# Relative attention: the shifted position scores of four heads side by side, value by value, on their way through memory

## The chip, the core and the metric

The kernel runs on one core of a Trainium2 chip. The metric is the device time of one execution in microseconds (us). The core has five engines that run their own instruction lists and meet at semaphores: TensorE (PE, with its weight loads as PEld), VectorE (DVE), ScalarE (ACT), GpSimd (POOL) and SyncE (SP), which here only issues transfers (DMAs). 16 DMA engines carry the transfers. Data lies in the on-chip memory (SBUF, 128 partitions), in PSUM, where TensorE writes, and in device memory.

## The reference, cut to what matters

The program is a decoder of two layers over an input of 32 x 128 x 128 numbers. The change touches one of its six parts, the relative attention of the second layer, 16 heads of 8 numbers each over 128 positions:

```python
def _relative_shift(x):
    b, h, s, _ = x.shape
    x = jnp.pad(x, ((0, 0), (0, 0), (0, 0), (1, 0)))
    x = x.reshape(b, h, s + 1, s)
    return x[:, :, 1:, :].reshape(b, h, s, s)
...
content_score = jnp.einsum('bhsp,bhtp->bhst', q + u, k)
pos_score = jnp.einsum('bhsp,htp->bhst', q + v, pos)
pos_score = _relative_shift(pos_score)
score = (content_score + pos_score) / jnp.sqrt(jnp.float32(P))
weights = jax.nn.softmax(score, axis=-1)
out = jnp.einsum('bhst,bhtp->bhsp', weights, val)
```

For each batch row and head, a 128 x 128 matrix of position scores gets a column of zeros on its left; its 128 x 129 numbers are then read as 129 rows of 128, and the first of these rows is dropped.

## The kernel before, in words

The parts of the decoder follow one another, with all 32 batches in each part before the next part begins. In the relative attention a batch's 16 heads are worked on in R = 4 rounds of PT = 4 heads, so there are 128 rounds. A round goes through these steps:

1. TensorE makes the position scores of the four heads (`position_product`, L2413) in a PSUM bank of 128 x 512 numbers.
2. ScalarE copies the bank to `pos_rows` in SBUF (`save_rows`, L1876), where each head's row has a place for one more number, zero, at its front. GpSimd writes these zeros once, ahead of the part.
3. SP writes the rows to the tensor `skew` in device memory (`write_rows`, L776). In each partition these are four runs of 129 numbers, 516 bytes each, one for each head.
4. SP reads them back to `pos_score` in SBUF, beginning 128 numbers later and in rows of 128 numbers (`read_shifted`, L786): this is the shift. In each partition these are four runs of 512 bytes.
5. TensorE makes the content scores of the round (`score_product`, L2417). VectorE adds both and takes each row's maximum, one head at a time (`add_max`, L1413: an addition of 128 numbers from PSUM and 128 from `pos_score`, four of them in a round, and behind each a short instruction that reads out the maximum), and then subtracts the maximum from all four heads at once (`take_max`, L1419).
6. TensorE turns the result (`turn_less`, L2459), ScalarE takes the exponential (`exps_turned`, L1891), TensorE multiplies with the values (`weigh_values`, L664), and once for each batch the output is divided, turned, projected and added to the input.

Each engine's list is written by hand in the function `body`, so the order of the work is fixed. Steps 1 to 4 run one to two batches ahead of step 5. `pos_rows`, `pos_score` and `skew` have two places each, for batches of even and odd number. SP issues in the order of `shift_positions`: a write, then a read of an earlier round, and so on. A write waits for ScalarE's copy (L773) and a read waits for its own write to have landed (L781), and what stands behind a waiting issue in SP's list waits with it.

After this part the memory of `pos_rows` serves again, as flat rows for the late weights and for the experts (`late_rows`, `rows_space`).

Of the kernel before, what the change touches and what calls it, by code (L numbers as in the profile page):

```python
# [5 lines left out]
F32 = mybir.dt.float32  # L6
# [3 lines left out]
ACT = mybir.ActivationFunctionType  # L10
AX = mybir.AxisListType

NB, S, D = 32, 128, 128
H, HD = 16, 8
R, PT = 4, 4
GW = 32
LN_EPS = 1e-5
RMS_EPS = 1.1920929e-07
# [24 lines left out]
def wait(eng, sem, count):  # L43

    if isinstance(count, int) and count <= 0:
        return
    eng.wait_ge(sem, count)  # L47
# [46 lines left out]
def decoder(nc, t, out):  # L94
    with ExitStack() as ctx:
        def sb(name, shape, dt=F32):
            return ctx.enter_context(nc.sbuf_tensor(name, shape, dt))
# [33 lines left out]
        kT = sb("kT", [128, 2, H // 2, S], BF16)  # L131
        values = sb("values", [S, 4, H, GW])
        outT = sb("outT", [128, R // 2, S])
        by_pairs = values[:, :, :, :].rearrange("s a (m e) g -> s a m (e g)", e=2).rearrange("s a m (x w) -> s a m x w", w=HD)
        SLOT_STEP = (GW + GW // 2) // HD

# [43 lines left out]
        kstack = sb("kstack", [128, 4, KEYS], BF16)  # L180
        v8 = sb("v8", [S, 4, 3, GW])

# [23 lines left out]
        Q, K = 1, 2  # L206
        shift_row = sb("shift_row", [S, D])
        posT = sb("posT", [128, H // 2, S], BF16)
        pos_rows = sb("pos_rows", [S, 2, H, S + 1])
        pos_score = sb("pos_score", [S, 2, H, S])  # L210
        summed = sb("summed", [S, 2, PT, S])
        topmost = sb("topmost", [S, 2, PT])
        skew = [nc.dram_tensor(f"skew{i}", (H, S * (S + 1)), F32, kind="Internal").ap() for i in range(2)]

        stats4 = sb("stats4", [S, 4, 6])
        meanvar4 = sb("meanvar4", [S, 2, 4, 2])
# [43 lines left out]
        parts3 = sb("parts3", [S, 4, 128], BF16)  # L260
        combineT = sb("combineT", [128, 2, 4, S], BF16)

        rows_space = pos_rows[:, :, :, :].rearrange("s a h k -> s (a h k)")
        silu = rows_space[:, 0:1024].rearrange("m (a t) -> m a t", a=2)
        hidden_a = rows_space[:, 1024:2048].rearrange("m (a t) -> m a t", a=2)
        gated = rows_space[:, 2048:2560]
# [54 lines left out]
        P = Phase()  # L321
# [83 lines left out]
                     key_rest[:, :], w_qx[:, :], w_cx[:, :], causal4[:, :, :].rearrange("s p k -> s (p k)").bitcast(F32),  # L405
                     w_kvx[:, :, :, :].rearrange("d a b h -> d (a b h)")]
        dead_places = [rows[:, i * D:(i + 1) * D] for rows, n in zip(dead_rows, (4, 4, 3, 3, 2, 8, 8, 1, 1, 1, 1, 2, 1)) for i in range(n)]
        late_rows = pos_rows[:, :, :, :].rearrange("s a h k -> s (a h k)")
        assert len(dead_places) == EARLY - 2 * NB

        def matrix(chunk, j):
# [240 lines left out]
        def out_rows(q, r, p):  # L652

            return q.out_bank[p * GW:(p + 1) * GW, (r // 2) * S:(r // 2 + 1) * S]

# [45 lines left out]
        def _(sp):  # L701
# [66 lines left out]

            def write_rows(n, par, r):

                heads = slice(r * PT, (r + 1) * PT)
                wait(sp, P.es, n * R + r + 1)
                sp.sem_inc(k0.carry, 1)  # L773
                wait(sp, P.placed[r], 16 * (n - 1))
                sp.sem_inc(k0.carry, 1)
                sp.dma_start(skew[par][heads].rearrange("h (i c) -> i h c", i=S), pos_rows[:, par, heads, :]).then_inc(P.skewed[r], 16)  # L776

            def read_shifted(n, par, r):
                heads = slice(r * PT, (r + 1) * PT)
                wait(sp, P.skewed[r], 16 * (n + 1))  # L780
                sp.sem_inc(k0.carry, 1)  # L781
                wait(sp, P.placed[r], 16 * n)
                sp.sem_inc(k0.carry, 1)
                wait(sp, P.add, (n - 2) * R + r + 1)
                sp.sem_inc(k0.carry, 1)
                sp.dma_start(pos_score[:, par, heads, :], skew[par][heads, S:S * (S + 1)].rearrange("h (i j) -> i h j", i=S))\  # L786
                  .then_inc(P.placed[r], 16)

            def shift_positions(n, four, left):
# [25 lines left out]
            for i in range(4):  # L815
                first, last = BACK[i]
# [9 lines left out]
        def _(pool):  # L826
# [21 lines left out]
            for half in range(2):  # L848
                ones_at = half * GW // 2 + HD
                last = pool.memset(values[:, :, half:H:2, ones_at:ones_at + 1], 1.0)  # L850
# [4 lines left out]
            for half in range(2):  # L855
                ones_at = half * GW // 2 + HD
                last = pool.memset(v8[:, :, half, ones_at:ones_at + 1], 1.0)
# [3 lines left out]
                pool.wait_ge(k0.kvzero, 3 + half)  # L861
                pool.memset(v8[half * STACK:(half + 1) * STACK, :, 2, ones_at:ones_at + 1], 1.0).then_inc(k0.kvzero, 1)
            pool.wait_ge(k0.kvzero, 5)
            pool.memset(pos_rows[:, :, :, 0:1], 0.0).then_inc(P.zeroed, 1)

            def rms_rsqrt(n, par):

# [159 lines left out]
        def _(dve):  # L1027
# [366 lines left out]
            def relative_attention():  # L1394
                def parts_of(n):

                    for which in (Q, K):
                        wait(dve, P.split, splits(n, which) + 1)
                        other_parts(dve, which, operand_slots(which), P.split, splits(n, which) + 1)

                def norm(n):
                    ln_stats(dve, P, n, n)
                    ln_apply(dve, P, n, n)

                def add_max(n, par, r):

                    wait(dve, P.s, n * R + r + 1)
                    wait(dve, P.placed[r], 16 * (n + 1))
                    wait(dve, P.pT_ps, n * R + r - 1)
                    wait(dve, P.less, n * R + r - 1)  # L1410
                    dve.sem_inc(k0.carry, 1)
                    for p in range(PT):
                        last = dve.tensor_tensor_reduce(summed[:, r % 2, p, :], P.score_bank[r % 2][:, p, :], pos_score[:, par, r * PT + p, :],  # L1413
                                                        1.0, -3.0e38, ALU.add, ALU.max, topmost[:, r % 2, p:p + 1])
                    last.then_inc(P.add, 1)

                def take_max(n, r):
                    wait(dve, P.add, n * R + r + 1)
                    dve.tensor_tensor(summed[:, r % 2, :, :], summed[:, r % 2, :, :],  # L1419
                                      topmost[:, r % 2, :].unsqueeze(2).broadcast_to([S, PT, S]), ALU.subtract).then_inc(P.less, 1)  # L1420

                def body(b, par, left):
                    later = not isinstance(b, int) or b > 0
                    take_max(b, 1)
                    if left >= 4:
                        ln_stats(dve, P, b + 4, b + 4)
                    if left == 3:
                        stats_in_tail(dve, 0)
                        stats_in_tail(dve, 1)
                    if left == 2:  # L1430
                        stats_in_tail(dve, 2)
                        stats_in_tail(dve, 3)
                    if left == 1:
                        stats_in_tail(dve, 4)
                    if later:
                        normalise(dve, P, b - 1)
                    add_max(b, par, 2)
                    take_max(b, 2)
                    add_max(b, par, 3)
                    take_max(b, 3)  # L1440
                    if left >= 1:
                        add_max(b + 1, 1 - par, 0)
                        take_max(b + 1, 0)
                        add_max(b + 1, 1 - par, 1)
                    if left == 1:
                        stats_in_tail(dve, 5)
                        stats_in_tail(dve, 6)
                    if later:
                        residual_y(dve, P, b - 1)
                    if left >= 4:  # L1450
                        ln_apply(dve, P, b + 4, b + 4)

                dve.wait_ge(ld.f, LOADS_F)
                dve.wait_ge(F.zeroed, 2)
                dve.tensor_copy(spreadb[0:3 * EX, :, :], spread[:, :, :]).then_inc(F.cast, 1)
                dve.memset(masked[:, :, EX:EX + PADS], -2.0).then_inc(F.pads, 1)
                residual_h(0, 0)
                residual_h(1, 1)
                dve.wait_ge(C.x, 1)
                norm(0)  # L1460
                residual_h(2, 0)
                residual_h(3, 1)
                norm(1)
                parts_of(0)
                residual_h(4, 0)
                residual_h(5, 1)
                norm(2)
                residual_h(6, 0)
                residual_h(7, 1)
                norm(3)  # L1470
                dve.wait_ge(C.x, NB // 4)
                add_max(0, 0, 0)
                take_max(0, 0)
                add_max(0, 0, 1)
                body_pairs(dve, body, tail=2)
                normalise(dve, P, NB - 1)
                residual_y(dve, P, NB - 1)
# [164 lines left out]
        def _(act):  # L1642
# [229 lines left out]
            def relative_attention():  # L1872
                def save_rows(n, par, r):
                    wait(act, P.e, n * R + r + 1)
                    wait(act, P.skewed[r], 16 * (n - 1))
                    act.activation(pos_rows[:, par, r * PT:(r + 1) * PT, 1:S + 1],  # L1876
                                   P.pos_bank.rearrange("s (p k) -> s p k", p=PT), ACT.Copy).then_inc(P.es, 1)

                def stage(n, four):

# [844 lines left out]
```

## Time and profile before

| | |
|---|---|
| time, median of 3 runs (lowest to highest) | 1290.56 us (1289.91 to 1293.02) |
| the profiled execution: its own time | 1304.98 us |
| its span from first to last instruction | 1303.2 us |
| mean granted clock of TensorE, share of full speed | 0.950 |
| first and last addition of the position scores (L1413) | 726.8 and 1029.9 us from the span's start |
| transfers through `skew` | 128 writes of 258.0 KB, 128 reads of 256.0 KB |

The profile is one execution, and its times are microseconds from the span's start. Busy time is the time in which an engine works on instructions; a row of waits names the instruction that waited, what ended the wait, the total, how many times it happened, and the longest. The DMA share is the mean busy share of the 16 DMA engines; it can read slightly over 1.

### The profile page before, as it was taken

How to read it: one execution, taken by the hardware profiler on the slowest of the kernel's cores; microseconds unless marked ns; L12 is line 12 of the kernel's file. 1: busy time of each engine (PE TensorE's matmuls, PEld its weight loads, DVE VectorE, ACT ScalarE, POOL GpSimd, SP SyncE). 2: the span in 40 equal slices, each digit the busy share in tenths (PEclk: the TensorE clock that was granted, in tenths of full speed). 3: DMA queues.
4: the chain of work that ended last, by engine and by line, in shares of the span. 5: the costliest groups of instructions: out<-in, count | busy, mean ns of one | idle time of the engine just before them, and what ended most of it. 6: DMA issues, size and time to landing. Idle time of an engine off the chain costs nothing. (4 is left out here: it accounts for less than half of the span.)

```text
span 1303.2 us, 39728 instructions
## 1 busy us (share of the span) xinstructions
PE 1061.3 (81%) x11977; PEld 700.4 (54%) x11993; DVE 940.5 (72%) x3566; ACT 806.8 (62%) x1649; POOL 528.3 (41%) x739
## 2 busy tenths in 40 slices
PE   3788888856887888885997788888887759999998
PEld 2455555533444444442884556565555546666665
DVE  3699999835776767674663688988888647777764
ACT  2699999944777777773333777787776422433331
POOL 6899999812222222220101456565656700000000
PEclk9899999986999999997998899999999768999999
DMA  7200000001000000000220899999998440000000
GB/s 195 60 11 11 8 10 6 3 20 48 2 2 0 0 0 0 0 1 27 60 61 13 205 217 226 233 229 225 221 232 214 117 130 1 17 9 8 8 9 17
DMA packets 175422, 93.03 MB, mean 71 GB/s; under 512 B 9386, under 2 KB 173492, under 8 KB 175076
## 3 DMA queue, kind: packets, MB, share of 16 engines
q1 hardware_dynamic: 174276, 91.44, 29.3%
q8 instruction: 46, 0.75, 0.3%
q10 hardware_dynamic: 1056, 0.48, 0.1%
q14 instruction: 44, 0.36, 0.1%
HBM read 53.88 MB, written 38.01 MB: 71 GB/s over the span
## 5 line engine op out<-in xcount | busy, mean ns | idle before, releaser
L569 PE MATMUL psum<-identb,stacks 128*128 128x128 bf16 x1800 | 138.4, 224 | 46.6 <-DVE stacks L1218 12.9
L871 POOL TENSOR_TENSOR rr<-ms_eps,minus_half 128x32 f32<-128x32 f32 x31 | 168.5, 5436 | 12.8 <-DVE ms_eps L1072 12.3
L1208 DVE TENSOR_REDUCE rowmax<-psum 128x4 f32<-128x768 f32 x128 | 123.1, 962 | 57.4 <-PE psum L2215 57.4
L569 PEld LDWEIGHTS psum<-identb,stacks 128*128 128x128 bf16 x1800 | 111.4, 100 | 79.6 <-issue 36.5
L1413 DVE CUSTOM_DVE_ANT_0 summed<-psum,pos_score 128x128 f32<-128x128 f32 x512 | 118.1, 286 | 32.5 <-PE psum L2417 15.2
L2005 ACT ACTIVATE pos_rows<-psum 128x512 f32<-128x512 f32 x72 | 43.0, 597 | 139.1 <-PE psum L2601 133.7
L385 POOL TENSOR_TENSOR rstd<-vareps,minus_half 128x4 f32 (+1 forms) x16 | 16.8, 1051 | 254.4 <-DVE vareps L376 230.8
L2459 PE MATMUL psum<-consts,summed 128*128 128x128 f32 x512 | 85.1, 291 | 42.6 <-DVE summed L1419 40.8
L1891 ACT ACTIVATE probsT<-psum 128x512 f32<-128x512 f32 x128 | 76.5, 598 | 58.5 <-PE psum L664 38.6
L1419 DVE TENSOR_TENSOR summed<-summed,topmost 128x512 f32<-128x512 f32 x128 | 95.5, 746 | 3.4
L926 POOL TENSOR_TENSOR rest<-staged,stacks 128x128 f32<-128x128 f32 x32 | 13.7, 428 | 207.6 <-ACT stacks L552 207.6
L2459 PEld LDWEIGHTS psum<-consts,summed 128*128 128x128 f32 x512 | 60.3, 147 | 67.0 <-DVE summed L1419 53.7
L2625 PEld LDWEIGHTS psum<-w_down,pos_rows 128*128 128x128 f32 x576 | 75.1, 194 | 36.0 <-issue 24.6
L1111 DVE TENSOR_REDUCE rowmax<-psum 128x4 f32<-128x512 f32 x128 | 87.2, 685 | 7.2 <-PE psum L2084 6.7
L664 PE MATMUL psum<-probsT,values 128*32 128x128 f32 x2048 | 85.5, 284 | 6.4 <-ACT probsT L1692 4.2
L1782 ACT ACTIVATE probsT<-psum 128x512 f32<-128x512 f32 x128 | 69.5, 599 | 23.5 <-PE psum L2228 23.5
L2625 PE MATMUL psum<-w_down,pos_rows 128*128 128x128 f32 x576 | 78.3, 280 | 2.7 <-DVE pos_rows L1598 2.0
L1876 ACT ACTIVATE pos_rows<-psum 128x512 f32<-128x512 f32 x128 | 76.9, 601 | 2.8 <-PE psum L2413 2.6
L2607 PE MATMUL psum<-summed,w_up 128*128 128x512 f32 x144 | 76.5, 613 | 0.0
L2601 PE MATMUL psum<-summed,w_up 128*128 128x512 f32 x144 | 75.5, 606 | 0.4
L1692 ACT ACTIVATE probsT<-psum 128x512 f32<-128x512 f32 x128 | 70.5, 615 | 7.2 <-PE psum L2096 7.1
L536 POOL CAST stacks<-staged 128x384 bf16<-128x384 f32 x62 | 35.9, 579 | 90.5 <-ACT staged L1883 74.8
(332 smaller groups left out, 2804.2 us busy)
## 6 DMA issues: line engine op xcount, KB each, us to landing
skew<-pos_rows SPq DMA_DIRECT2D x128, 258.0 KB, 5.3
pos_score<-skew SPq DMA_DIRECT2D x128, 256.0 KB, 4.7
ctxT<-in_ctx_dram SPq DMA_DIRECT2D x1, 2048.0 KB, 8.3
yT<-in_ctx_dram SPq DMA_DIRECT2D x32, 64.0 KB, 1.9
ctxT<-in_ctx_dram SPq DMA_DIRECT2D x32, 64.0 KB, 1.9
out_dram<-X SPq DMA_DIRECT2D x8, 256.0 KB, 2.3
hidden<-in_x_dram SPq DMA_DIRECT2D x27, 64.0 KB, 1.8
pos_rows<-in_ctx_dram SPq DMA_DIRECT2D x25, 64.0 KB, 1.9
```

The lines of the kernel that those rows point to most:

```text
L569: last = pe.transpose(turned[:, t, :], stacks[:, which, 2 * t:2 * t + 2, :].rearrange("s h k -> s (h k)"), identb[:, :])
L664: last = pe.matmul(out_rows(q, r, p), v, probsT[:, r % 2, p, :], start=(r % 2 == 0), stop=(r % 2 == 1), skip_group_check=True)
L871: pool.tensor_tensor(out=rr[:, par, :], in0=ms_eps[:, :], in1=minus_half[:, :], op=ALU.pow).then_inc(A.rr, 1)
L1111: dve.tensor_reduce(rowmax[:, par, first:first + 2 * PT - 1:2], A.max_bank[r % 2].rearrange("s (p k) -> s p k", p=PT), AX.X, ALU.max, nega ...
L1208: dve.tensor_reduce(rowmax[:, par, PT * r:PT * r + PT].rearrange("s (h b) -> s b h", b=2), B.max_space, AX.X, ALU.max, negate=True).then_i ...
L1413: last = dve.tensor_tensor_reduce(summed[:, r % 2, p, :], P.score_bank[r % 2][:, p, :], pos_score[:, par, r * PT + p, :], 1.0, -3.0e38, AL ...
L1419: dve.tensor_tensor(summed[:, r % 2, :, :], summed[:, r % 2, :, :], topmost[:, r % 2, :].unsqueeze(2).broadcast_to([S, PT, S]), ALU.subtra ...
L1876: act.activation(pos_rows[:, par, r * PT:(r + 1) * PT, 1:S + 1], P.pos_bank.rearrange("s (p k) -> s p k", p=PT), ACT.Copy).then_inc(P.es, 1)
L1891: act.activation(probsT[:, r % 2, :, :].rearrange("k p s -> k (p s)"), P.prob_bank[r % 2], ACT.Exp).then_inc(P.p, 1)
L2459: last = pe.transpose(P.prob_bank[r % 2][:, p * S:(p + 1) * S], summed[:, r % 2, p, :], ident)
L2607: pe.matmul(F.h3_bank[par], w_up3[:, k, :], x, start=True, stop=True).then_inc(F.h3, 1)
L2625: last = pe.matmul(F.y_bank[:, b * D:(b + 1) * D], hidden_a[:, par, b * S:(b + 1) * S], w_down[:, k, :], start=(k == 0 and b == 0), stop=( ...
```

## The change

A constant `SIDE = 4` is added. The four heads of a round no longer lie one behind another in a row but side by side: the first number of each of the four heads, then the second number of each, and so on. `pos_rows` goes from [128, 2, 16, 129] to [128, 2, 4, 129, 4], `pos_score` from [128, 2, 16, 128] to [128, 2, 4, 128, 4], and `skew` accordingly. The shift is then one of 4 x 128 numbers for all four heads at once, and each transfer has one run in each partition: 2064 bytes where there were four of 516, and 2048 bytes where there were four of 512. The bytes are the same. ScalarE's copy still reads its bank in order and writes each head's numbers 16 bytes apart. VectorE's addition reads each head's numbers 16 bytes apart. No instruction is added, removed or moved on any engine; the rows for the late weights and the experts keep their places.

```diff
+SIDE = 4
...
-        pos_rows = sb("pos_rows", [S, 2, H, S + 1])
-        pos_score = sb("pos_score", [S, 2, H, S])
+        pos_rows = sb("pos_rows", [S, 2, H // SIDE, S + 1, SIDE])
+        pos_score = sb("pos_score", [S, 2, H // SIDE, S, SIDE])
...
-        skew = [nc.dram_tensor(f"skew{i}", (H, S * (S + 1)), F32, kind="Internal").ap() for i in range(2)]
+        skew = [nc.dram_tensor(f"skew{i}", (H // SIDE, S * (S + 1) * SIDE), F32, kind="Internal").ap() for i in range(2)]
...
             def write_rows(n, par, r):
-                heads = slice(r * PT, (r + 1) * PT)
+                heads = slice(r * PT // SIDE, (r + 1) * PT // SIDE)
...
-                sp.dma_start(skew[par][heads].rearrange("h (i c) -> i h c", i=S), pos_rows[:, par, heads, :]).then_inc(P.skewed[r], 16)
+                sp.dma_start(skew[par][heads].rearrange("h (i c) -> i h c", i=S), pos_rows[:, par, heads, :, :].rearrange("s h k e -> s h (k e)"))\
+                  .then_inc(P.skewed[r], 16)
...
             def read_shifted(n, par, r):
-                heads = slice(r * PT, (r + 1) * PT)
+                heads = slice(r * PT // SIDE, (r + 1) * PT // SIDE)
...
-                sp.dma_start(pos_score[:, par, heads, :], skew[par][heads, S:S * (S + 1)].rearrange("h (i j) -> i h j", i=S))\
+                sp.dma_start(pos_score[:, par, heads, :, :].rearrange("s h k e -> s h (k e)"),
+                             skew[par][heads, S * SIDE:S * (S + 1) * SIDE].rearrange("h (i j) -> i h j", i=S))\
...
-            pool.memset(pos_rows[:, :, :, 0:1], 0.0).then_inc(P.zeroed, 1)
+            pool.memset(pos_rows[:, :, :, 0:1, :], 0.0).then_inc(P.zeroed, 1)
...
-                        last = dve.tensor_tensor_reduce(summed[:, r % 2, p, :], P.score_bank[r % 2][:, p, :], pos_score[:, par, r * PT + p, :],
+                        last = dve.tensor_tensor_reduce(summed[:, r % 2, p, :], P.score_bank[r % 2][:, p, :], pos_score[:, par, (r * PT + p) // SIDE, :, p % SIDE],
...
-                    act.activation(pos_rows[:, par, r * PT:(r + 1) * PT, 1:S + 1],
-                                   P.pos_bank.rearrange("s (p k) -> s p k", p=PT), ACT.Copy).then_inc(P.es, 1)
+                    beside = pos_rows[:, par, r * PT // SIDE:(r + 1) * PT // SIDE, 1:S + 1, :].rearrange("s h k e -> s h e k")
+                    act.activation(beside, P.pos_bank.rearrange("s (h e k) -> s h e k", e=SIDE, k=S), ACT.Copy).then_inc(P.es, 1)
```

The routing step of the experts, which the prediction draws on, is untouched. It works on small tiles of VectorE (L1509): `top` is [128, 4, 4, 2, 2], and a pair's larger values, `hi`, take up 2 of each 4 numbers in it.

```python
member = scores4[:, :, :].rearrange("s k (g i j) -> s (k g) i j", g=4, i=2)
tt(hi, member[:, :, :, 0], member[:, :, :, 1], ALU.max),      # top<-scores
tt(best1, hi[:, :, 0], hi[:, :, 1], ALU.max),                 # best<-top
tt(hi[:, :, 0], lo[:, :, 0], lo[:, :, 1], ALU.max),           # top<-top
tt(best2, best2, hi[:, :, 0], ALU.max),                       # best<-best,top
tt(gscore.rearrange("s k g -> s (k g)"), best1, best2, ALU.add),   # group_score<-best
```

## Rows read from the trace of the kernel before

**Rows 1.** The page: span, busy time, share and instructions of each engine.
```profile
span 1303.2 us, 39728 instructions
PE 1061.3 (81%) x11977; PEld 700.4 (54%) x11993; DVE 940.5 (72%) x3566; ACT 806.8 (62%) x1649; POOL 528.3 (41%) x739
```

**Rows 2.** The page: DMA share in 40 slices of 32.6 us, in tenths.
```profile
DMA  7200000001000000000220899999998440000000
```

**Rows 3.** Busy time by stretch: the steady part of the relative attention.
```profile
780.00:980.00 200.00, 167.07 (x2276) 117.52 (x2279) 175.13 (x951) 157.96 (x324) 120.64 (x217) 1.00 1.02 228
```
The columns are the stretch, its length, busy time (and instructions) of PE, PEld, DVE, ACT and POOL, TensorE's granted clock, DMA share, GB/s.

**Rows 4.** VectorE's groups by line, 780 to 980 us.
```profile
L1413 DVE CUSTOM_DVE_ANT_0 summed<-psum,pos_score 128x128 f32<-128x128 f32 x348 | 80.2, 286 | 19.8 <-PE psum L2417 8.6 <-DMA pos_score<-skew 5.1 <-PE psum L2459 3.0
L1419 DVE TENSOR_TENSOR summed<-summed,topmost 128x512 f32<-128x512 f32 x87 | 65.4, 752 | 2.3
```

**Rows 5.** VectorE in order of time: one round's four additions and what follows.
```profile
840.84 0.28 DVE L1413 CUSTOM_DVE_ANT_0 summed<-psum,pos_score 128x128 f32<-128x128 f32 x1
...
841.48 0.28 DVE L1413 CUSTOM_DVE_ANT_0 summed<-psum,pos_score 128x128 f32<-128x128 f32 x1
...
841.69 0.28 DVE L605 TENSOR_TENSOR X<-X,psum 128x128 f32 x1
```

**Rows 6.** Waits of VectorE, 780 to 980 us: total, times, longest.
```profile
DVE summed L1413 <- PE psum L2417: 8.6, 19, 0.5
DVE summed L1413 <- DMA pos_score<-skew: 5.1, 11, 1.0
DVE summed L1413 <- PE psum L2459: 3.0, 4, 0.8
```

**Rows 7.** Waits of SP's list, 780 to 980 us.
```profile
SPq L773 <- ACT pos_rows L1876: 45.9, 59, 1.6
SPq L781 <- DMA skew<-pos_rows: 41.4, 53, 1.8
```

**Rows 8.** DMA issues: count, KB each, median us from issue to landing.
```profile
skew<-pos_rows SPq DMA_DIRECT2D x128, 258.0 KB, 5.3
pos_score<-skew SPq DMA_DIRECT2D x128, 256.0 KB, 4.7
```

**Rows 9.** Busy time by stretch: loads with runs of 2 to 8 KB (columns of Rows 3).
```profile
1061.00:1064.00 3.00, 0.00 (x0) 0.00 (x0) 2.70 (x12) 0.00 (x0) 0.56 (x1) 0.50 0.98 341
```

**Rows 10.** The routing step on VectorE (L1509): duration in ns, minimum/median/maximum.
```profile
L1509 DVE TENSOR_TENSOR top<-scores x16: 183/192/195, 1070.3 to 1256.0; 128x32 f32<-128x32 f32 x16
L1509 DVE TENSOR_TENSOR best<-top x16: 185/186/188, 1070.7 to 1256.4; 128x16 f32<-128x16 f32 x16
...
L1509 DVE TENSOR_TENSOR top<-top x8: 189/191/191, 1071.2 to 1256.6; 128x16 f32<-128x16 f32 x8
L1509 DVE TENSOR_TENSOR best<-best,top x8: 186/186/189, 1071.4 to 1256.9; 128x16 f32<-128x16 f32 x8
L1509 DVE TENSOR_TENSOR group_score<-best x8: 174/174/176, 1071.6 to 1257.1; 128x16 f32<-128x16 f32 x8
L1509 DVE TENSOR_TENSOR group_gt<-group_score x8: 224/224/226, 1071.8 to 1257.3; 128x64 f32<-128x64 f32 x8
```

**Rows 11.** ScalarE's groups by line, 780 to 980 us.
```profile
L1876 ACT ACTIVATE pos_rows<-psum 128x512 f32<-128x512 f32 x86 | 51.7, 601 | 0.0
L576 ACT ACTIVATE kT<-psum 128x1024 bf16<-128x1024 bf16 x22 | 22.4, 1017 | 0.0
```

**Rows 12.** VectorE's casts to bf16: 16 numbers 128 bytes apart, 64 in runs.
```profile
L1216 DVE CAST stacks<-rowmax x32: 203/204/207, 306.8 to 593.5; 128x16 bf16<-128x16 f32 x32
...
L1584 DVE CAST parts<-combine x8: 195/195/195, 1077.5 to 1272.6; 128x64 bf16<-128x64 f32 x8
```

**Rows 13.** Busy time by stretch, where TensorE's granted clock falls (columns of Rows 3).
```profile
760.00:770.00 10.00, 6.76 (x93) 4.89 (x94) 6.55 (x36) 5.95 (x14) 5.73 (x10) 0.99 0.99 215
770.00:780.00 10.00, 9.68 (x110) 6.54 (x108) 8.83 (x46) 7.85 (x16) 5.23 (x10) 0.84 0.79 198
```

More of the change, by code:

```diff
@@ L261, in decoder @@
         combineT = sb("combineT", [128, 2, 4, S], BF16)
-        rows_space = pos_rows[:, :, :, :].rearrange("s a h k -> s (a h k)")
+        rows_space = pos_rows[:, :, :, :, :].rearrange("s a h k e -> s (a h k e)")
         silu = rows_space[:, 0:1024].rearrange("m (a t) -> m a t", a=2)
@@ L407, in decoder @@
         dead_places = [rows[:, i * D:(i + 1) * D] for rows, n in zip(dead_rows, (4, 4, 3, 3, 2, 8, 8, 1, 1, 1, 1, 2, 1)) for i in range(n)]
-        late_rows = pos_rows[:, :, :, :].rearrange("s a h k -> s (a h k)")
+        late_rows = rows_space
         assert len(dead_places) == EARLY - 2 * NB
```

## The prediction, made before the changed kernel ran

> **What bounds the kernel now.** I read the page first. Over the whole span TensorE is the busiest engine [rows 1], but that is a mean over six parts. The slices of DMA share show where the change lies: the relative attention is the one long stretch in which the DMA engines are full [rows 2]. So I took the steady part of it alone, 780 to 980 us [rows 3]. The reader is to see two resources close together there: the DMA engines with a share of 1.02 at 228 GB/s, and VectorE busy 175.13 of 200 us. ScalarE has 157.96, TensorE 167.07 at full clock.
>
> Which of the two sets the pace is told by the waits. There are 348 additions in the stretch [rows 4], so 87 rounds of 200/87 = 2.30 us. Of each, VectorE works 2.013 us and idles 0.286. Of its idle time only 5.1 us in 200 ended with a landing of `pos_score`; 11.6 us ended with TensorE [rows 6]. SP's list waits 45.9 us for ScalarE's rows and 41.4 us for writes to land [rows 7], so transfers are not piling up in front of it: they take long (5.3 and 4.7 us [rows 8]) but begin early enough. The DMA engines are full and yet nearly hidden; VectorE is the bound, with little room under it.
>
> **What the change does to the transfers.** The bytes stay and the runs become four times as long. The nearest row with long runs is a stretch of loads with runs of 2 to 8 KB: 341 GB/s at a share of 0.98 [rows 9], against 228 at 1.02. A round's 514 KB, some 526,000 bytes, need 2.30 us of full engines at 228 GB/s and would need some 1.5 us at 341. So the transfers should land sooner and their share fall. What that can give is what VectorE waits for them, 5.1/87 = 0.06 us a round, and at the very most its whole idle time, 0.286 us. SP issues as many transfers as before, behind the same waits; nothing there costs more.
>
> **What it does to VectorE's additions.** Each addition now reads `pos_score` in steps of 16 bytes. The trace of before has such reads, in the routing step [rows 10]. `group_score<-best` reads two operands of 16 numbers that lie together and takes 174 ns. `best<-best,top` reads one of them in steps of 16 bytes and takes 186; `best<-top`, both, 186. The length costs (224 - 174)/48 = 1.04 ns a number, from the tile of 64. `top<-scores` with 32 numbers in steps of 8 bytes takes 192, which is 174 + 16 x 1.04 = 191: a step of 8 bytes costs nothing, one of 16 costs 12 ns on 16 numbers.
>
> How does this grow to 128? Three readings give the bounds. If it is one amount for each instruction: 12 ns. If it grows with the length: 12/16 x 128 = 96 ns. If the rate halves, and the first few numbers of a short tile are covered: 128 x 1.04 = 133 ns. That 32 numbers fall on the line through 16 and 64 says that the shape of an operand costs nothing by itself, and three different instructions with the step pay (186, 186, 191): this speaks for a price by number. I take 115 ns, the middle of the last two.
>
> Four additions in a round follow each other at 0.21 us, 0.85 us in all (840.84 to 841.69 [rows 5]); a start comes well before the instruction ahead has ended, and I take the whole price into that distance, since it is the stream of numbers that becomes longer. So 4 x 0.115 = 0.46 us of work a round. No other work of VectorE covers it: it is the engine at the bound.
>
> **What comes back.** With 0.46 us more in each round, all that VectorE waits for has more time. The DMA part, 0.06 us, goes. Of the 11.6/87 = 0.13 us for TensorE I take half as gone, since a content score must only be there when the additions and the subtraction of the round before are through, and these get longer. That leaves 0.286 - 0.125 = 0.16 us of idle time.
>
> **ScalarE's copy.** It writes in steps of 16 bytes. The nearest rows: `top<-top` writes so as well as reading so, 191 against 186, so 5 ns on 16 numbers, 0.16 us on 512. Below: nothing. Above: a halved rate, at (1017 - 601)/512 = 0.81 ns a number [rows 11], 0.42 us. ScalarE works 157.96/87 = 1.82 us a round, so 2.24 at most, under VectorE's 2.013 + 0.46 = 2.47. I take it as covered. Without that cover it would cost up to the same 0.42 us. The copy stands one batch ahead of its use, and the sooner landing takes up what it loses.
>
> **The sum.** A round goes from 2.30 to 2.47 + 0.16 = 2.63 us, so +0.335 us, and 128 rounds give +43 us. The profiled execution took 1304.98 us around its span of 1303.2 and would go to 1348; the median of the runs shown, 1290.56, is 14 us lower, and the change of 43 us is put on it: **1333.5 us**. This kernel's measurement can tell about 0.3%, 4 us, from no change.
>
> **Rivals.**
>
> *The additions pay little, and the transfers give something (the other side).* The place is `add_max`, the price 12 ns or less an addition, 0.05 us a round. If 0.06 to 0.2 us of the idle time go with the full DMA engines, the round falls by 0.01 to 0.15 us, and 128 rounds by 1 to 19 us, so 1272 to 1290, and near 1280 at the middle. It decides below 0.125/4 = 31 ns an addition. For it: the DMA engines are full, so other waits may hide theirs. Against it: 12 ns are there already with 16 numbers. The Trainium skill's page "SBUF — State Buffer", section "Door 1: The DMA port swizzle (why `[64,N]` ≈ `[32,N]`)", has both sides of this: "need ≥2 hits per line to absorb SRAM access latency", on lines of 16 bytes, which would make each of the 128 reads pay, and "how far you can stride for free depends on dtype: 4 fp32", by which a step of four fp32 would still be free. By the second reading this rival would hold; the row of `best<-best,top` in this trace (186 against 174) goes with the first. Faster 0.10, within 0.3% 0.04.
>
> *ScalarE or TensorE becomes the bound as well.* Casts on VectorE that write 16 bf16 numbers 128 bytes apart take 204 ns where 64 in runs take 195 [rows 12], so by 1.04 ns a number they pay (204 - 145)/16 = 3.7 ns a number; 512 of those would be 1.9 us, a round of 3.7 us, and 180 us more than now. Against it: `top<-top`, with fp32 and the same step as here, pays 0.3. For TensorE: after a stretch in which it was busy 6.76 of 10 us the granted clock fell to 0.84, and it then needed 9.68 of 10 us [rows 13]; 0.84 is a mean over the two levels, 2.4 and 1.2 GHz. The change gives TensorE longer pauses; whether the clock then falls more often, no row tells. If it did, its share of VectorE's waits could grow from 0.13 to some 0.35 us a round, 28 us more, about 1362. Together 0.16, most of it the clock.
>
> *The transfers do not get faster.* If the long runs were cut up again or ran on fewer engines, a round would keep its 0.06 us of waiting: 1341. It lies inside the forecast's range.
>
> **The range.** The forecast's own bounds: 96 ns and an idle time that shrinks to 0.06 us give 2.013 + 0.384 + 0.06 = 2.46, +20 us, 1311. 133 ns and the whole idle time kept give 2.013 + 0.532 + 0.286 = 2.83, +68 us, 1359. The forecast holds 0.70. For 8 in 10 I go up to 1370, which takes in most of the clock's case, and down to 1300, a price of about 70 ns. Below lie the 0.14 of the first rival, above the far end of the second. Slower by over 0.3%: 0.70 + 0.16 = 0.86.
>
> **What the profile after would show.** Additions (L1413 of before) of 380 to 420 ns instead of 286, and starts 0.31 to 0.35 us apart. A DMA share near 0.6 in the steady part, with landings of 3 to 4 us. Waits of VectorE for `pos_score` gone. VectorE busy over 0.92 of the steady part. ScalarE's copy between 0.60 and 1.03 us. All other parts unchanged. The prediction is wrong if the additions keep their 286 ns, if the copy goes past 1.03 us and ScalarE's busy time passes VectorE's, or if the granted clock in the steady part leaves 1.00 for long.

## The result, and the profile after

| | before | changed |
|---|---|---|
| time, median of 4 runs (lowest to highest) | 1291.79 us (1289.91 to 1295.54) | 1328.83 us (1327.44 to 1329.06) |
| profiled execution, its span | 1303.2 us | 1327.1 us |
| mean granted clock | 0.950 | 0.951 |

The ratio is 1.0276, 95% interval 1.0258 to 1.0295: the change made the kernel 37 us slower. It lies in the relative attention: from the first to the last addition of the profile it is 303.1 us before and 331.1 after, 28 us more. What follows the last addition is 273.3 us before and 270.1 after. So the two profiled executions are 24 us apart, and the timed ones 37: the profiled execution of the kernel before, 1304.98 us, was 13 us slower than its median, and no profile shows where these 13 us lie.

First the page of the changed kernel, DMA share in 40 slices, and the DMA issues. The stretch of nines of [rows 2] has become one of sixes, and landings went from 5.3 and 4.7 us [rows 8] to 2.8 and 3.0, a little under the 3 to 4 us forecast. How much of this is due to the long runs shows below, in `short_runs_stepped_add`.

```profile
DMA  7200000001000000001212666666666440000000
...
skew<-pos_rows SPq DMA_DIRECT2D x128, 258.0 KB, 2.8
pos_score<-skew SPq DMA_DIRECT2D x128, 256.0 KB, 3.0
```

Then the steady part by stretch, with the columns of [rows 3], and its groups on VectorE and ScalarE, which answer to [rows 4, 11].

```profile
780.00:980.00 200.00, 163.21 (x2057) 112.07 (x2055) 187.98 (x870) 175.64 (x296) 106.63 (x196) 0.97 0.67 208
...
L1416 DVE CUSTOM_DVE_ANT_0 summed<-psum,pos_score 128x128 f32<-128x128 f32 x316 | 102.2, 379 | 7.3 <-PE psum L2420 3.7 <-issue 1.9
L1880 ACT ACTIVATE pos_rows<-psum 128x512 f32<-128x512 f32 x79 | 88.7, 1122 | 0.2
L1422 DVE TENSOR_TENSOR summed<-summed,topmost 128x512 f32<-128x512 f32 x80 | 60.4, 755 | 2.1
```

VectorE's work rose from 175 to 188 us in 200, while it got through fewer additions, 316 where there were 348. One addition takes 379 ns instead of 286, and the subtraction (L1422) what it took. ScalarE's copy went from 601 to 1122 ns. Of VectorE's idle time no row names a landing any more.

One round's four additions in order of time, against [rows 5]: they start 0.30 us apart, where it was 0.21.

```profile
841.27 0.38 DVE L1416 CUSTOM_DVE_ANT_0 summed<-psum,pos_score 128x128 f32<-128x128 f32 x1
...
841.58 0.37 DVE L1416 CUSTOM_DVE_ANT_0 summed<-psum,pos_score 128x128 f32<-128x128 f32 x1
...
841.88 0.37 DVE L1416 CUSTOM_DVE_ANT_0 summed<-psum,pos_score 128x128 f32<-128x128 f32 x1
```

The length of a round (the work on four heads) is read below as the distance from the first addition of the 21st round to that of the 101st, over 80: before (960.18 - 774.51)/80 = 2.32 us, changed (978.32 - 775.45)/80 = 2.54 us. VectorE's work in a round is its busy time in 780 to 980 us, times this length, over 200: 2.03 us before, 2.38 after. The rest, 0.29 and 0.15 us, is idle.

### The profile page after: what moved, and what is told of

It reads as the page before. It is cut to its first block and busy times, and to the rows that moved or that the text cites. A ratio compares the mean times of both kernels' runs of the same rounds, so it can differ in the third digit from the quotient of the medians.

```text
span 1327.1 us, 39728 instructions
## 1 busy us (share of the span) xinstructions
PE 1069.4 (81%) x11977; PEld 703.2 (53%) x11993; DVE 984.8 (74%) x3566; ACT 857.7 (65%) x1649; POOL 523.8 (39%) x739
## 5 line engine op out<-in xcount | busy, mean ns | idle before, releaser
L1416 DVE CUSTOM_DVE_ANT_0 summed<-psum,pos_score 128x128 f32<-128x128 f32 x512 | 165.2, 379 | 16.9 <-PE psum L2420 11.3
L1880 ACT ACTIVATE pos_rows<-psum 128x512 f32<-128x512 f32 x128 | 142.9, 1116 | 3.8 <-PE psum L2416 3.3
L2008 ACT ACTIVATE pos_rows<-psum 128x512 f32<-128x512 f32 x72 | 43.0, 597 | 136.7 <-PE psum L2604 131.3
L2462 PE MATMUL psum<-consts,summed 128*128 128x128 f32 x512 | 88.5, 299 | 50.3 <-DVE summed L1422 48.3
L1422 DVE TENSOR_TENSOR summed<-summed,topmost 128x512 f32<-128x512 f32 x128 | 95.9, 749 | 3.3
```

What stands on the lines that cost most here:

```text
L1880: act.activation(beside, P.pos_bank.rearrange("s (h e k) -> s h e k", e=SIDE, k=S), ACT.Copy).then_inc(P.es, 1)
L2462: last = pe.transpose(P.prob_bank[r % 2][:, p * S:(p + 1) * S], summed[:, r % 2, p, :], ident)
```

## The experiments

Three theories were set against each other. The first: VectorE sets the pace, the step of its reads is the loss, the rest is covered. The second: ScalarE's longer copy is the loss, or a good part of it. The third: the long runs are worth nothing that shows. The kernels with `flat` or `stepped` in their names change the order in which numbers are read or written, for the time alone; `side2`, `side2_again`, `side2_swap`, `swap_copy` and `after_again` compute everything.

| kernel | runs | stepped add | stepped copy | median us | ratio to before (95%) | round | VectorE works | idle |
|---|---|---|---|---|---|---|---|---|
| before | 4 x 516 bytes | no | no | 1289.24 to 1298.84 | 1 | 2.32 | 2.03 | 0.29 |
| `flat_both` | 2064 | no | no | 1291.03 | 0.9947 (0.9924 to 0.9970) | 2.26 | 2.05 | 0.21 |
| `flat_add` | 2064 | no | yes | 1308.07 | 1.0081 (1.0054 to 1.0109) | 2.37 | 2.02 | 0.35 |
| `flat_copy` | 2064 | yes | no | 1325.42 | 1.0213 (1.0174 to 1.0251) | 2.55 | 2.38 | 0.17 |
| changed, `after_again` | 2064 | yes | yes | 1326.08 | 1.0274 (1.0249 to 1.0299) | 2.54 | 2.37 | 0.17 |
| `swap_copy` | 2064 | yes | on the read side | 1325.12 | 1.0272 (1.0240 to 1.0304) | 2.54 | 2.37 | 0.17 |
| `short_runs_stepped_add` | 4 x 516 | yes | no | 1327.53 | 1.0284 (1.0259 to 1.0309) | 2.56 | 2.41 | 0.15 |
| `short_runs_stepped_copy` | 4 x 516 | no | yes | 1306.60 | 1.0122 (1.0098 to 1.0147) | 2.38 | 2.03 | 0.35 |
| `side2` | 2 x 1032 | 8 bytes | 8 bytes | 1291.03 | 0.9939 (0.9919 to 0.9959) | 2.26 | 2.05 | 0.21 |

The kernels ran in three groups. In them the kernel before had medians of 1298.84 us (`flat_both`, `flat_add`, `flat_copy`, `side2`), 1289.24 us (the next four) and 1296.88 us (the last three below); so kernels of different groups are compared by more than their ratios.

**One part undone at a time.**

```diff
 flat_add, flat_both:
-  pos_score[:, par, (r * PT + p) // SIDE, :, p % SIDE]
+  pos_score[:, par, r, :, :].rearrange("s k e -> s (k e)")[:, p * S:(p + 1) * S]
 flat_copy, flat_both:
-  act.activation(beside, P.pos_bank.rearrange("s (h e k) -> s h e k", e=SIDE, k=S), ACT.Copy)
+  act.activation(pos_rows[:, par, r, 1:S + 1, :].rearrange("s k e -> s (k e)"), P.pos_bank, ACT.Copy)
```

Expected of `flat_add`: 

> One part undone: the addition reads 128 neighbouring numbers of pos_score again (so it adds numbers of mixed heads, and the output is not the reference's); long runs and ScalarE's stepped copy stay. Theory 1 (the step of the addition's reads is the loss): additions back at 286 ns with starts 0.21 us apart, VectorE busy about 2.01 us a round, 512 x 93 ns = 48 us of its work gone, time 1280 to 1292. Theory 2 (ScalarE's copy, 1.12 us instead of 0.60, holds up the chain): the time stays above 1310. Theory 3 (long runs give nothing that shows): 1292 or a little above, because the copy is then the only thing that is left.

Expected of `flat_copy`: 

> The other part undone: ScalarE copies 512 neighbouring numbers to 512 neighbouring places (so the heads' numbers come in another order, and the output is not the reference's); long runs and the addition's stepped reads stay. Theory 1: the copy goes back to about 600 ns, the additions stay at 379, and the time stays within 4 us of the changed kernel, 1324 to 1330, since VectorE has 2.38 of 2.53 us a round. Theory 2: 15 us or more come back, below 1315.

Expected of `flat_both`: 

> Both steps undone, the long runs alone (the heads' numbers come in another order on both sides, and the output is not the reference's). What the transfers by themselves are worth: if VectorE's idle time of 0.286 us a round came down to the 0.15 us that it has in the changed kernel, 128 rounds give 17 us, time about 1275. Theory 3, that the waits shrank only because the additions became longer: 1285 to 1292. DMA share: about 0.75 to 0.8, since the rounds are shorter than in the changed kernel. If theory 2 holds it beats flat_add by 10 us or more; by theory 1 the two are within 5 us of each other.

`flat_add` contradicts the first theory in its pure form. The additions are back at 287 ns, and yet the kernel is 0.8% slower than before. Its 1308.07 us lie above the 1280 to 1292 of the first theory and just under the 1310 of the second. The rows of its steady part show why: stretch, groups, and two waits.

```profile
780.00:980.00 200.00, 165.26 (x2217) 115.83 (x2218) 170.21 (x924) 185.34 (x317) 119.94 (x212) 1.00 0.72 221
...
L1416 DVE CUSTOM_DVE_ANT_0 summed<-psum,pos_score 128x128 f32<-128x128 f32 x336 | 77.6, 287 | 24.3 <-PE psum L2420 21.2 <-issue 2.1
...
DVE summed L1416 <- PE psum L2420: 21.2, 42, 0.8
...
PE psum L2420 <- ACT pos_rows L1880: 12.1, 38, 0.4
```

Now ScalarE is the busiest engine, 185.34 of 200 us. TensorE waits for the copy to free the bank, the content scores come late, and VectorE waits for them 21.2 us where it waited 8.6 in [rows 6]. Beside plain additions the stepped copy costs 1.0081 - 0.9947, 1.3% or 17 us.

`flat_copy` takes the copy back to 601 ns and keeps the additions at 377: the round stays at 2.55 us, and 1325.42 us is what the first theory had expected and 10 us more than the second allowed. `flat_both`, the long runs alone, gains 0.5%, some 7 us: 1291.03 us lies in the range of the third theory (1285 to 1292) and not near the 1275 of transfers that take the idle time away. From the first to the last addition it takes 295.2 us, where the kernel before took 303.1, so the gain shows in this part. Here VectorE keeps an idle time of 0.21 us a round, where 0.15 had been expected if the transfers were behind all that the changed kernel had lost of it. `flat_both` and `flat_add` differ by 17 us, so by its own words (10 us or more) the second theory holds as well, for additions of 286 ns. What VectorE's additions wait for in the steady part of `flat_both`:

```profile
DVE summed L1416 <- PE psum L2419: 10.0, 22, 0.5
DVE summed L1416 <- issue: 2.1, 11, 0.2
```

The waits for TensorE have not become shorter than in [rows 6] (10.0 against 8.6 us); those for landings, and what was put down to TensorE's turning (L2459), are gone.

**One part done at a time, and the copy turned round.**

```diff
 short_runs_stepped_add (from the kernel before):
-  pos_score[:, par, r * PT + p, :]
+  pos_score[:, par, r * PT:(r + 1) * PT, :].rearrange("s p k -> s (p k)").rearrange("s (k e) -> s k e", e=PT)[:, :, p]
 short_runs_stepped_copy (from the kernel before):
-  act.activation(pos_rows[:, par, r * PT:(r + 1) * PT, 1:S + 1],
+  beside = pos_rows[:, par, r * PT:(r + 1) * PT, :].rearrange("s p k -> s (p k)")[:, PT:PT * (S + 1)].rearrange("s (k e) -> s e k", e=PT)
+  act.activation(beside,
 swap_copy (from the changed kernel):
-  act.activation(beside, P.pos_bank.rearrange("s (h e k) -> s h e k", e=SIDE, k=S), ACT.Copy)
+  act.activation(pos_rows[:, par, r, 1:S + 1, :], P.pos_bank.rearrange("s (e k) -> s k e", e=SIDE), ACT.Copy)
```

In `short_runs_stepped_copy` the zeros that GpSimd writes stand together at the front of the round's four rows.

Expected of `after_again`, the changed kernel itself: 

> The changed kernel once more, beside the next three on one chip, so that small differences between them can be read. 1325 to 1332 us; additions 379 ns, copy 1.12 us, 2.54 us a round.

Expected of `swap_copy`: 

> The changed kernel with one edit: ScalarE's copy reads its PSUM bank in steps of 512 bytes and writes 512 neighbouring places, instead of reading in order and writing 16 bytes apart; the result in pos_rows is the same and the computation is whole. If the copy's 0.52 us more come from writing with a step, it goes back to about 0.60 us; if from any step on either side, it stays near 1.1 us. By the theory that the copy is covered while VectorE sets the pace, the time stays within 4 us of the changed kernel either way; by the rival that the copy costs some 8 us, a short copy gives these back.

Expected of `short_runs_stepped_add`: 

> The kernel before, with its short runs and its plain copy, and one part of the change alone: the addition reads 128 numbers of the round's four rows in steps of 16 bytes (so it adds numbers of mixed heads, and the output is not the reference's). Theory: VectorE sets the pace at 2.53 to 2.57 us a round, the DMA share falls to about 0.93 because the rounds are longer, and the time is within 5 us of the changed kernel, 1322 to 1333: the long runs are worth nothing there. Rival: the waits for the short transfers stay, 0.06 us a round or more, and the time is 8 us or more above the changed kernel.

Expected of `short_runs_stepped_copy`: 

> The kernel before, with its short runs and its plain addition, and the other part alone: ScalarE writes its copy in steps of 16 bytes over the round's four rows (so the rows hold the numbers in another order, and the output is not the reference's). If the copy alone costs what it did with long runs (ScalarE busy over 0.92 of the steady part, 2.37 us a round), the time is 1305 to 1315. If full DMA engines and a full ScalarE add up, it is 1320 or more.

`swap_copy` makes the copy short again, and nothing comes of it:

```profile
L1879 ACT ACTIVATE pos_rows<-psum 128x512 f32<-128x512 f32 x78 | 46.9, 602 | 0.6 <-PE psum L2415 0.3
```

1325.12 us against 1326.08 for the changed kernel beside it, ratios 1.0272 and 1.0274, a round of 2.54 us in both. So beside stepped additions the copy is covered, as the first theory has it; where the additions are plain, it costs 17 us. The copy's price is on its writes alone: it reads the bank in steps of 512 bytes for nothing.

`short_runs_stepped_add` is the kernel before with nothing but the stepped reads, and it is as slow as the whole change: 1327.53 against 1326.08 us. The changed kernel has the longer copy beside its long runs; `swap_copy` has the long runs and a copy as short as here, and took 1325.12 us. So the long runs are worth some 2 us there, and the runs of the two overlap (1326.61 to 1328.67 and 1323.63 to 1329.04). Its steady part, its additions and its transfers:

```profile
780.00:980.00 200.00, 160.48 (x2074) 110.42 (x2072) 188.34 (x862) 146.10 (x294) 115.03 (x198) 0.97 0.76 206
...
L1413 DVE CUSTOM_DVE_ANT_0 summed<-psum,pos_score 128x128 f32<-128x128 f32 x315 | 101.6, 378 | 7.1 <-PE psum L2417 3.4 <-issue 1.9
...
skew<-pos_rows SPq DMA_DIRECT2D x128, 258.0 KB, 3.5
pos_score<-skew SPq DMA_DIRECT2D x128, 256.0 KB, 3.6
```

The DMA share is 0.76 here, not the 0.93 that was expected. At 206 GB/s the same short runs need a share of 0.76, at 228 GB/s 1.02 [rows 3], and they land in 3.5 us instead of 5.3. So of the changed kernel's fall to 2.8 us the larger part comes with longer rounds alone, without long runs. The packets of a round are the same in both kernels, and they took 0.76 x 2.56 = 1.95 us of the engines here and 1.02 x 2.32 = 2.37 us in the kernel before. So the share is not work alone. That packets stood in each other's way in the kernel before, and the share counted that time too, is the likely reading; no run singles it out.

`short_runs_stepped_copy` came out at 1306.60 us, as expected of a full ScalarE (185.43 us busy in 200) without anything added for the transfers, which at 222 GB/s and a share of 0.83 (1.97 us of the engines a round) landed in about 4 us.

**Two heads side by side.** The routing step had paid nothing for steps of 8 bytes, so SIDE = 2 should keep half of the long runs' gain without the price.

```diff
-SIDE = 4
+SIDE = 2
```

Expected of `side2`: 

> One size changed: SIDE = 2, two heads side by side, runs of 1032 and 1024 bytes, steps of 8 bytes; the computation is whole. The routing step paid nothing for steps of 8 bytes (192 ns with 32 numbers). Theory 1, price only where each number has a 16-byte line of its own: additions of 286 to 295 ns; the copy between 0.60 and 0.86 us; 512 packets a round instead of 1024, DMA share 0.8 to 0.9; VectorE's idle time 0.15 to 0.25 us a round, time 1275 to 1290, so faster than before by up to 16 us. The rival, that any step but the smallest costs in proportion to it: additions of 317 ns or more (a third of 93 ns), time 1295 to 1305.

Steady part, groups and issues of `side2`:

```profile
780.00:980.00 200.00, 170.90 (x2314) 119.94 (x2310) 181.80 (x981) 164.52 (x334) 123.05 (x222) 1.00 0.81 234
...
L1416 DVE CUSTOM_DVE_ANT_0 summed<-psum,pos_score 128x128 f32<-128x128 f32 x351 | 80.7, 284 | 12.9 <-PE psum L2420 10.0 <-issue 1.9
...
L1880 ACT ACTIVATE pos_rows<-psum 128x512 f32<-128x512 f32 x89 | 58.4, 656 | 0.0
...
skew<-pos_rows SPq DMA_DIRECT2D x128, 258.0 KB, 3.5
pos_score<-skew SPq DMA_DIRECT2D x128, 256.0 KB, 3.9
```

The additions take 284 ns, so a step of 8 bytes is free for VectorE; the copy takes 656, so it is nearly free for ScalarE. The round is that of `flat_both`, 2.26 us, so two heads keep not half but all of the long runs' gain, and the whole kernel beats the one before in this group: 0.9939 (0.9919 to 0.9959). Its 1291.03 us lie a microsecond above the range that had been expected. Two more runs, and a new profile of the kernel before beside them:

Expected of `before_again`: 

> The kernel before, unchanged, with a profile of its own. Its first profiled execution took 1304.98 us, its timed runs between 1288.5 and 1305.7 us. If transfers that queue are the source of this spread, a profiled execution near 1290 us shows about 2.25 us a round, landings near 4 us and a DMA share near 0.85, and one near 1305 us shows what the first profile showed, 2.32 us, 5.3 us and 1.02. If the spread comes from elsewhere, the round is the same in both.

Expected of `side2_again`: 

> SIDE = 2 once more, on whatever chip this is: 1287 to 1293 us. Where the runs of the kernel before are near 1290 us, the ratio is within 0.3% of 1; where they are near 1299 us, it is 0.994 as in the first run.

Expected of `side2_swap`, SIDE = 2 with the copy turned round: 

> SIDE = 2, and ScalarE's copy reads the bank in steps of 512 bytes and writes in order; the computation is whole. The copy goes from 0.66 us to 0.60 us; ScalarE has slack there, so the time is that of SIDE = 2 within 3 us.

`side2_again` took 1291.43 us, 0.9950 (0.9934 to 0.9967). `side2_swap` took 1289.81, 0.9944 (0.9926 to 0.9962), with a copy of 602 ns: the same as `side2`, as expected. `before_again` took 1298.17 us in the median, 1.0006 (0.9991 to 1.0021) of the kernel before, and its profiled execution 1300.4. Its steady part:

```profile
780.00:980.00 200.00, 168.26 (x2252) 118.06 (x2245) 175.02 (x945) 157.35 (x322) 119.05 (x214) 0.99 1.00 226
...
DVE summed L1413 <- DMA pos_score<-skew: 4.4, 7, 2.3
```

This is what the first profile showed: landings that are waited for, a share of 1.00, a round of (956.35 - 768.03)/80 = 2.35 us. The kernel before ran between 1288.5 and 1305.7 us over all groups, 1.3% apart; `side2` in its two groups between 1288.6 and 1294.9. The two profiled executions of 1300 and 1305 us do not show where this spread comes from. The faster one has the longer round, and from its first to its last addition it takes 304.7 us against 303.1; what it gains lies ahead of this part (722.6 us against 726.8) and behind it (271.2 against 273.3). No execution near 1290 us was profiled, so whether the crowded transfers make up the rest of the spread is open, and so is whether `side2` gains anything where the kernel before runs at 1290. Against both profiles `side2`, `side2_again` and `side2_swap` are 7 to 9 us shorter in this part: 295.7 to 295.9 us from the first to the last addition.

## Why the prediction was right, point by point

The direction, the engine at the bound and the kind of loss held. The price of the step, the bound on ScalarE's copy, the reading of the DMA share and the make-up of the idle time did not.

**VectorE as the bound: right.** All kernels with stepped additions have a round of 2.54 to 2.56 us, whatever their runs and their copy.

**The price of a stepped read: right in kind, the size 115 taken, 93 measured** (379 - 286 ns). Of the three readings of the 12 ns in [rows 10] the proportional one, 96 ns, was right: 0.75 ns a number with 16 numbers, 0.73 with 128. Halving the rate was the wrong end, and taking the middle made four additions 0.46 us longer where they became 0.36 (0.30 against 0.21 us apart) and VectorE's work 2.38 us a round where 2.47 was forecast. The Trainium skill's page "SBUF — State Buffer", section "Door 1: The DMA port swizzle (why `[64,N]` ≈ `[32,N]`)", wants at least two hits on each line of 16 bytes. This trace agrees with that: 284 ns with steps of 8 bytes, 379 with steps of 16. The same section counts a step of 4 fp32 as free. The trace disagrees with this second reading, by the same 379 ns, and the measurement decides.

**What comes back: 0.16 us of idle time forecast, 0.15 measured, but made up otherwise.** That the longer additions give all else more time was right, and it needs no faster transfer: `short_runs_stepped_add` has the same 0.15 us with short runs. The waits for landings went, as forecast. Of the waits for TensorE I kept half. At full clock none of them is left: the 3.7 us in the group's row after the change are three waits of 1.18 to 1.26 us, each behind a fall of TensorE's clock (see the rivals below). So the near agreement of the two sizes is luck in part.

**What the transfers can give: the step that read the row wrongly.** I took a share of 1.02 as engines that were full, and 514 KB as 2.30 us of their work. The runs showed a share of 0.76 for nine tenths of that traffic, and 1.95 us of the engines for the packets that I had put at 2.30. The forecast of the share (0.6, measured 0.67) and the landings (3 to 4 us, measured 2.8 and 3.0) came out near, but the larger part of both falls came with the longer rounds: short runs beside stepped additions have 0.76 and 3.5 us. The long runs alone are worth 0.5%, inside the bound that I had set from VectorE's idle time.

**ScalarE's copy: covered, as forecast, but its upper bound was too low.** I set it at 1.03 us, by a halved rate; it is 1.12, so 1.02 ns more for each number instead of 0.81. The nearest row, 0.16 us on 512 numbers, was one of VectorE and gave less than a third of the 0.52 us that ScalarE paid. VectorE's 2.38 us a round covered it with little to spare: ScalarE was busy 175.64 of 200 us. My bound of 0.42 us a round without that cover was far from what it costs: `flat_add` has a round 0.12 us longer than `flat_both`, since ScalarE had pauses to give.

**The sum: 43 us forecast, 37 measured, and 24 between the two profiled executions** (1327.1 - 1303.2). Against the profile that the sum was made from, it was 19 us too high. Some 15 of these are the price of the step: VectorE's work grew by 0.35 us a round instead of 0.46, so the round by 0.22 instead of 0.335, which is 28 us over 128 rounds. The other 4 lie ahead of this part and behind it, which I took as unchanged. In the timed runs the miss does not show, as the profiled execution of the kernel before was itself some 13 us slower than its timed ones, while that of the changed kernel was not. So it is luck that the forecast of 1333.5 us, the profile's sum put on the median, landed 4.7 us from the 1328.83 measured.

**The rivals.** Cheap additions with a gain from the transfers: `side2` is this case, and it came out faster by 0.5 to 0.6% in both of its groups, where the price is indeed nothing. ScalarE as the bound: seen in `flat_add`, not in the change. TensorE's clock: it fell, at about a sixth of the price that this rival had. Two neighbouring stretches of the changed kernel, and an addition in the second:

```profile
840.00:850.00 10.00, 8.09 (x109) 5.46 (x107) 9.63 (x45) 8.89 (x16) 5.61 (x11) 1.00 0.68 213
850.00:860.00 10.00, 8.48 (x99) 6.01 (x96) 8.34 (x43) 8.20 (x15) 4.71 (x10) 0.83 0.62 194
...
858.55 0.39 DVE L1416 CUSTOM_DVE_ANT_0 summed<-psum,pos_score 128x128 f32<-128x128 f32 x1 [1.18 <-PE psum L2420]
```

In the second, part of it at the lower of the two clock levels, VectorE does 8.34 us of work in 10 instead of 9.63, and an addition waits 1.18 us for content scores. There are four such falls between 850 and 990 us, each with a wait of 1.18 to 1.26 us, so about 5 us, which belong to the 28; the rival had put 28 us on the clock alone. From 780 to 980 us the granted clock was 0.97 in all five profiles with additions in steps of 16 bytes, and 0.99 or 1.00 in the eight others. So the falls come with the longer rounds; what brings them about no run singles out.

## What to carry to other kernels

Longer runs bought with a step on an engine's side must be priced on that engine: a step that puts every number in a 16-byte place of its own made an addition a third longer and a copy nearly twice as long, and a step of 8 bytes next to nothing. Look in the trace for a small instruction with the same step; its extra time per number held from 16 numbers to 128 on VectorE, and was no guide to ScalarE. A DMA share of 1 need not mean that the engines' work fills the time: what a transfer is worth shows when the engine that waits for it is taken out, or slowed.

## What the runs showed of the hardware that was not expected

- A step on the write side of ScalarE costs more than one on the read side of VectorE: 521 ns on 512 numbers with 16 bytes (1.02 ns each), 55 ns with 8 bytes (0.11 each), against 93 on 128 (0.73 each) and nothing. Reading PSUM in steps of 512 bytes cost ScalarE nothing (602 against 601 ns).
- The share and the landing time of the same short runs rose steeply at the end: 0.76 and 3.5 us at 206 GB/s, 0.83 and 4 us at 222, 1.02 and 5.3 us at 228. Runs of 1032 and 1024 bytes carried 234 GB/s at 0.81, runs of 2064 and 2048 bytes the same at 0.79: most of the gain was there with two heads.
